# A recurrent layer and a mixture of experts on eight cores: one more group of down projections in high and low parts

## The chip, the cores and the metric

The kernel runs on the 8 cores of one Trainium2 chip. Each core handles 512 of the 4096 tokens with all the weights, and the cores exchange nothing. The metric is the device time of the slowest core, in microseconds (us). Each core has five engines that work side by side: TensorE (PE in the rows, its weight loads PEld), VectorE (DVE), ScalarE (ACT), GpSimd (POOL) and SyncE (SP), which here only issues transfers. Each engine takes its instructions in order, and engines wait for each other on semaphores.

## The reference

The input x is normalised over its 128 features. To x are added a diagonal complex recurrence over each sequence of 256 steps (with a skip term `inputs * D_skip`), and a mixture of 64 experts of which 8 are used per token, plus a shared expert:

```python
xn = _layernorm(x, axis=-1)
Bu = jnp.einsum('hd,btd->bth', B_norm, xn)            # B_norm, diag_lambda complex
h  = diag_lambda * h + bu_t                           # a scan over t
lru = jnp.einsum('bth,dh->btd', hs, C_complex).real + xn * D_skip
...
expert_out = silu(xn @ gw.T) * (xn @ uw.T) @ dw.T     # for each of 64 experts, I = 88
routed = jnp.einsum('eth,te->th', expert_out, rw)     # rw: weights of the 8 chosen experts
shared = silu(xn @ Sg.T) * (xn @ Su.T) @ Sd.T         # hidden size 176
out = x + lru + routed + shared
```

## The kernel before

**Units and groups.** The hidden columns of all experts are cut into U = 46 units. Units 0 and 1 are the shared expert; the others hold 128 hidden columns each and come in 11 groups of four, so that group 1 is units 6 to 9, group 2 is units 10 to 13 and group 4 is units 18 to 21. For a unit TensorE computes the gate (into a bank `p_g` or `p_s`) and the up (`p_u`), ScalarE applies silu (`silu`), VectorE multiplies the up by the routing weight (`up`) and then by the gate (`product`), which gives `hid`, and TensorE adds the unit's down projection into `p_y` (`down`). The downs trail: after the gate and up of unit 14 stands the down of unit 10.

**High and low parts.** A float32 product is made of three cheaper passes (`three_passes`): high weight by high data, low weight by high data, high weight by low data. The high part is a rounded copy, made by ScalarE (`block_hi` for a block of weights, `hi` for a unit's `hid`); the low part is the difference, made by GpSimd (`block_lo`, and `lo` for `hid`), or for the units in `DVE_LO` by VectorE (`unit_lo`). Units in `FULL` (groups in `FULL_GROUPS`) have their down as one matmul of full float32 instead and need no parts of `hid`. A weight block has the number 3 * group + kind (0 gate, 1 up, 2 down): block 5 is the down of group 1, block 8 that of group 2, blocks 9 and 10 are gate and up of group 3.

**What sets the order.** Every engine's program is written out by a loop over the units, with tables that say at which unit a further step stands: `SLOT_OF` for blocks, `HIGH_SLOT` and `LOW_SLOT` for transfers that GpSimd issues, `NEGATE_SLOT`, `between` and `recurrence`. Groups 4 to 9 get their parts by transfers: `high_part` loads the weights, ScalarE negates them (`negate`), and `low_part` loads them again and adds them to the negated ones. The gate of unit 18 waits for the low part of group 4. On GpSimd a turn of the loop is:

```python
for u in range(EARLY, U - GU):
    if u in LOW_SLOT:
        low_part(LOW_SLOT[u])
    if u in HIGH_SLOT:
        high_part(HIGH_SLOT[u])
    if u in POOL_LO:
        lo(u)
    for b in slot_blocks(u):
        block_lo(b)
    if u in between:
        between[u]()
```

On ScalarE a unit's `hi` stands three units behind its silu (two from unit 16 on): `hi(9)` follows `silu(12)`. `down(u)` waits for the low part of `hid` ahead of its first pass. `carry` is the skip term, x times `D_skip` plus the residual; its result is read at the very end. `gamma` is three small steps of GpSimd behind `block_lo(8)`.

Of the kernel before, what the change touches and what calls it, by code (L numbers as in the profile page):

```python
# [55 lines left out]
def build(nc, x_tok, x_feat, small, shared_down, lru_mats, routed, out):  # L56
# [3 lines left out]
    PG = E // NG  # L60
    R = P // E
    GROUPS, _, KINDS, GU, _ = routed.shape
    SH = shared_down.shape[0]
    SC = shared_down.shape[1]
    SEQ = 256
    NSEQ = T // SEQ
    U = SC + GROUPS * GU
    W = GU * P
    BLOCKS = GROUPS * KINDS
# [7 lines left out]

    HI_TRAIL = ((16, 3), (U, 2))
    DOWN_TRAIL = ((7, 7), (10, 6), (11, 5), (15, 4), (40, 5), (U, 4))
    FULL_GROUPS = (0, 1, GROUPS - 1)  # L80
    SUMMED_GROUPS = range(4, GROUPS - 1)
    W_RING = 5
    RAW_RING = 4
# [4 lines left out]
    with ctx:  # L88
# [93 lines left out]
        FOUR_GATES = 16  # L182
# [55 lines left out]
        def rows(u):  # L238
            return P if u >= SC else SH
# [38 lines left out]

        FULL = [u for u in range(U) if u < SC or (u - SC) // GU in FULL_GROUPS]
        SPLIT = [u for u in range(U) if u not in FULL]  # L280
        HEAD_BLOCKS = [0, 1, 3, 4, 6, 7]
        SLOT_OF = {9: 7, 10: 8, 8: 9, 11: 10, BLOCKS - 3: U - 10, BLOCKS - 2: U - 9}
        HIGH_SLOT = {5: 4, 9: 5} | {GU * i - 12: i for i in SUMMED_GROUPS[2:]}
        NEGATE_SLOT = {11: 4} | {GU * i - 6: i for i in SUMMED_GROUPS[1:]}
        LOW_SLOT = {10: 4} | {GU * i - 7: i for i in SUMMED_GROUPS[1:]}
        LATER_BLOCKS = sorted(SLOT_OF, key=SLOT_OF.get)
        BLOCK_ORDER = HEAD_BLOCKS + LATER_BLOCKS

        DVE_LO = [u for u in SPLIT if u >= FOUR_GATES and u % 2 == 0]
        POOL_LO = [u for u in SPLIT if u not in DVE_LO]  # L290

        def slot_blocks(u):
            return [b for b in LATER_BLOCKS if SLOT_OF[b] == u]

# [12 lines left out]
        def wait_lo(eng, u):  # L307
            if u in DVE_LO:
                eng.wait_ge(lo_dve, DVE_LO.index(u) + 1)
            else:  # L310
                eng.wait_ge(lo_ready, POOL_LO.index(u) + 1)
# [10 lines left out]
        def wait_up(eng, u):  # L322
            eng.wait_ge(up_ready, u - EARLY + 1)

        def wait_place_free(eng, u):

            v = u - RING
            if v in FULL:
                eng.wait_ge(y_done, v + 1)
            else:  # L330
                wait_lo(eng, v)

        def wait_bank_free(eng, u, bank):
# [6 lines left out]
            if bank == UP_BANK[v]:  # L340
# [3 lines left out]
                else:  # L344
                    wait_up(eng, v)
            elif v in DVE_LO:
                wait_lo(eng, v)
# [5 lines left out]
        def trailing(u, trail):  # L353

            def upto(v):
                return v - next(n for until, n in trail if v < until)

            return [v for v in range(upto(u - 1) + 1, upto(u) + 1) if v >= 0]
# [7 lines left out]
        def hid_place(u):  # L366

            if u < EARLY:
                return early_silus[u][0:rows(u), :]
            return banks[GATE_BANK[u]][:, :] if u in DVE_LO else hid[:, u % RING, :]  # L370

# [202 lines left out]
        def _(act):  # L574
            act.preload_act_table(ACT.Sigmoid)

            def block_hi(b):
                act.wait_ge((first_loaded, first_loaded, first_down_loaded)[b] if b < KINDS else raw_loaded[b // KINDS],
                            16)
                wait_part_free(act, b)  # L580
                act.copy(block_part(b, 0), raw_block(b)).then_inc(w_hi_ready, 1)  # L581
# [13 lines left out]
            def negate(i):  # L595

                act.wait_ge(high_loaded[i], 16)
                act.activation(group_parts(i, 1), group_parts(i, 0).bitcast(F32), ACT.Copy, scale=-1.0).then_inc(
                    negated, 1)

            def drive_out(k):

                act.wait_ge(drive_ready, k + 1)
                act.copy((IM, RE)[k], p_s[:, :]).then_inc(drive_moved, 1)

            def silu(u):
                act.wait_ge(g_ready, u + 1)
                gate = banks[GATE_BANK[u]][0:rows(u), :]

                act.activation(early_silus[u][0:rows(u), :] if u < EARLY else gate, gate, ACT.Silu).then_inc(  # L610
                    silu_ready, 1)

            def up_out(u):
                act.wait_ge(u_ready, u + 1)
                act.copy(early_ups[u][0:rows(u), :], banks[UP_BANK[u]][0:rows(u), :]).then_inc(early_ready, 1)

            def hi(u):
                wait_hid(act, u)
                if u - RING in SPLIT:
                    act.wait_ge(y_done, u - RING + 1)  # L620
                act.copy(hid_parts[0][:, u % RING, :], hid_place(u)).then_inc(hi_ready, 1)  # L621
# [52 lines left out]
            def state_hi_im():  # L674
                state_hi(1)

            recurrence = {6: weight_out, 11: angle, 13: turns, 14: whole_turns, 23: decay_table, 18: sine, 19: cosine,
                          20: drive_tables, 38: state_hi_re, 41: state_hi_im}
            DRIVE_OUT_SLOTS = [11, 13]

            def lru_hi():
                act.wait_ge(lru_loaded, 16)
                act.copy(lru_w[0][:, :, :], raw_lru[:, :, :]).then_inc(lru_hi_ready, 1)

            head = {0: [3], 1: [4], 4: [6], 5: [7]}
            for u in range(U):
                silu(u)
                if u < EARLY:
                    up_out(u)
                for v in trailing(u, HI_TRAIL):  # L690
                    if v in SPLIT:
                        hi(v)
                if u in DRIVE_OUT_SLOTS:
                    drive_out(DRIVE_OUT_SLOTS.index(u))
                for b in head.get(u, []) + slot_blocks(u):
                    block_hi(b)
                if u in NEGATE_SLOT:
                    negate(NEGATE_SLOT[u])
                if u == 8:
                    lru_hi()  # L700
                if u in recurrence:
                    recurrence[u]()

        @block.vector
        def _(dve):
# [59 lines left out]
            def product(u):  # L765
                wait_up(dve, u)
                dve.wait_ge(silu_ready, u + 1)
                if u >= RING and u not in DVE_LO:
                    wait_place_free(dve, u)
# [98 lines left out]
            angle, turns, less = (angles[:, k, :] for k in range(3))  # L868
# [23 lines left out]
            def carry():  # L892
# [1 line left out]
                dve.scalar_tensor_tensor(carried, x_T[:, :], col_in(D_SKIP), x_res[:, :],  # L894
                                         ALU.mult, ALU.add).then_inc(carried_ready, 1)

            recurrence = {15: [(turned, "less_a")], 16: [(turned, "less_b")],
                          24: [(rotated, "in_re")], 26: [(rotated, "in_im")],
                          27: [(scan, 0, 0), (scan, 0, 1)], 28: [(scan, 1, 0)], 29: [(scan, 1, 1)],
                          35: [(rotated, "h_re")], 39: [(rotated, "h_im")], 41: [(carry,)]}  # L900
            for u in range(EARLY, U):
                up(u)
                for f, *k in recurrence.get(u, []):
# [214 lines left out]
```

## Time and profile before

| | |
|---|---|
| median of 3 runs | 128.83 us (128.71 to 128.96) |
| the profiled execution | 128.71 us |
| its span on the slowest core (core 0) | 126.8 us, so 1.9 us lie around it |
| spans of the cores | 113.3 to 126.8 us |
| busy on core 0 | PE 123.0 us (97%), DVE 87.8 (69%), POOL 77.1 (61%), ACT 69.8 (55%) |

The span runs from the first to the last instruction of a core. Busy time of TensorE is modelled, because its matmuls overlap; starts of instructions are what to count by. Idle time of an engine counts only where the engine that sets the end waits for it.

### The profile page before, as it was taken

Reading aid. Unit: us, or ns where it says so; the run is one execution under the profiler, and the core shown is the slowest. Engines: PE = TensorE matmul, PEld = TensorE weight load, DVE = VectorE, ACT = ScalarE, POOL = GpSimd, SP = SyncE. Lnnn points to the kernel's source line nnn. Section 1 sums busy time; section 2 is a strip of 40 time slices with the busy share of each in tenths; the row PEclk is TensorE's granted clock in tenths of the full one; section 3 lists DMA queues with packets and bytes.
Section 4 is the critical chain, followed back from the end, with each engine's and each line's share of the span. In section 5 each row is a group of like instructions: output and inputs, shape, how many; then the busy total and the mean of one; then the engine's idle time right before and its main releaser. Section 6 shows DMA issues by size and latency. Waiting matters only on the chain.

```text
span 126.8 us, 1507 instructions; the slowest of 8 cores (113.3 to 126.8 us)
## 1 busy us (share of the span) xinstructions
PE 123.0 (97%) x456; PEld 94.3 (74%) x456; DVE 87.8 (69%) x176; ACT 69.8 (55%) x122; POOL 77.1 (61%) x83
## 2 busy tenths in 40 slices
PE   6999999999999999999999999999999999999991
PEld 2387887666666688888888888888888888888770
DVE  1758983996314467686687799986699698895422
ACT  4069996343172897698675665665347643733000
POOL 3458899985722769975497780473844978741000
PEclk9999988888888888888888888888888888888887
DMA  3999930007195927768979929918400000000002
GB/s 59 187 337 323 334 110 0 5 0 225 39 330 171 178 50 246 122 137 161 242 145 227 204 31 256 209 22 149 100 0 0 0 0 0 0 0 0 0 0 83
DMA packets 3706, 14.84 MB, mean 117 GB/s; under 512 B 411, under 2 KB 1139, under 8 KB 3699
## 3 DMA queue, kind: packets, MB, share of 16 engines
q0 software_dynamic: 1728, 9.44, 33.1%
q1 hardware_dynamic: 1971, 5.32, 14.4%
q8 instruction: 3, 0.05, 0.2%
q14 instruction: 4, 0.03, 0.1%
HBM read 14.49 MB, written 0.26 MB: 116 GB/s over the span
## 4 chain that ended last, share of the span: by engine, by line
PE 97%; DVE 1%; issue 0%
PE p_y L985 10%; PE p_u L949 9%; PE p_u L951 9%; PE p_u L950 9%; PE p_g L950 8%; PE p_g L951 8%; PE p_g L949 8%; PE p_y L951 7%; PE p_y L950 7%; PE p_y L949 7%; PE p_y L929 4%; PE p_s L951 2%; PE p_s L950 2%; PE p_s L949 2%; PE p_s L1027 1%; PE p_g L1001 0%
## 5 line engine op out<-in xcount | busy, mean ns | idle before, releaser
L755 DVE TENSOR_TENSOR up_w<-p_u,weight_T 128x512 f32<-128x512 f32 x41 | 28.1, 686 | 16.6 <-PE p_u L951 13.3
L610 ACT ACTIVATE p_g<-p_g 128x512 f32<-128x512 f32 x34 | 19.9, 586 | 35.0 <-PE p_g L951 34.9
L502 POOL TENSOR_TENSOR hid_lo<-hid,hid_hi 128x512 fp32r<-128x512 f32 x19 | 25.4, 1369 | 19.4 <-ACT hid_hi L621 19.3
L949 PE MATMUL p_u<-x_hi,w_hi 128*128 128x512 f32 x44 | 19.1, 434 | 0.0
L951 PE MATMUL p_u<-x_lo,w_hi 128*128 128x512 f32 x44 | 19.0, 432 | 0.0
L950 PE MATMUL p_u<-x_hi,w_lo 128*128 128x512 f32 x44 | 19.0, 431 | 0.0
L949 PE MATMUL p_g<-x_hi,w_hi 128*128 128x512 f32 x37 | 18.8, 509 | 0.0
L458 POOL TENSOR_TENSOR w_lo<-raw_w,w_hi 128x512 fp32r<-128x512 f32 x12 | 15.8, 1327 | 1.3 <-ACT w_hi L581 1.3
L951 PE MATMUL p_g<-x_lo,w_hi 128*128 128x512 f32 x37 | 15.9, 430 | 0.0
L950 PE MATMUL p_g<-x_hi,w_lo 128*128 128x512 f32 x37 | 15.9, 430 | 0.0
L864 DVE TENSOR_TENSOR hid_lo<-p_g,hid_hi 128x512 fp32r<-128x512 f32 x13 | 8.9, 685 | 9.2 <-ACT hid_hi L621 9.2
L770 DVE TENSOR_TENSOR hid<-p_g,up_w 128x512 f32<-128x512 f32 x20 | 13.8, 689 | 0.9 <-PE p_y L985 0.4
L949 PE MATMUL p_y<-hid_hi,w_hi 128*128 128x512 f32 x32 | 13.9, 434 | 0.0
L950 PE MATMUL p_y<-hid_hi,w_lo 128*128 128x512 f32 x32 | 13.9, 433 | 0.0
L951 PE MATMUL p_y<-hid_lo,w_hi 128*128 128x512 f32 x32 | 13.9, 433 | 0.0
L985 PE MATMUL p_y<-hid,raw_w 128*128 128x512 f32 x20 | 12.0, 697 | 0.0
L621 ACT CAST hid_hi<-hid 128x512 fp32r<-128x512 f32 x19 | 11.5, 612 | 0.0
L951 PEld LDWEIGHTS p_u<-x_lo,w_hi 128*128 128x128 f32 x44 | 9.5, 217 | 1.9
L950 PEld LDWEIGHTS p_u<-x_hi,w_lo 128*128 128x128 f32 x44 | 9.6, 217 | 1.9
L949 PEld LDWEIGHTS p_u<-x_hi,w_hi 128*128 128x128 f32 x44 | 9.5, 216 | 1.9
L949 PEld LDWEIGHTS p_g<-x_hi,w_hi 128*128 128x128 f32 x37 | 8.0, 216 | 3.2 <-issue 1.2
L950 PEld LDWEIGHTS p_g<-x_hi,w_lo 128*128 128x128 f32 x37 | 8.0, 217 | 3.2 <-issue 1.8
(171 smaller groups left out, 214.7 us busy)
## 6 DMA issues: line engine op xcount, KB each, us to landing
w_hi<-routed POOLq DMA_DIRECT2D x6, 768.0 KB, 6.4
w_lo<-routed POOLq DMA_DIRECT2D x6, 768.0 KB, 8.9
raw_w<-routed SPq DMA_DIRECT2D x4, 768.0 KB, 8.9
raw_w<-routed SPq DMA_DIRECT2D x1, 512.0 KB, 6.0
x_in<-x_tok SPq DMA_DIRECT2D x2, 128.0 KB, 2.7
raw_w<-routed SPq DMA_DIRECT2D x1, 256.0 KB, 8.1
raw_lru<-lru_mats SPq DMA_DIRECT2D x1, 256.0 KB, 8.2
x_res<-x_feat SPq DMA_DIRECT2D x1, 256.0 KB, 11.9
```

The lines of the kernel that those rows point to most:

```text
L458: pool.tensor_tensor(block_part(b, 1), raw_block(b), block_part(b, 0).bitcast(F32), ALU.subtract).then_inc(w_lo_ready, 1)
L502: pool.tensor_tensor(hid_parts[1][:, u % RING, :], hid[:, u % RING, :], hid_parts[0][:, u % RING, :].bitcast(F32), ALU.subtract).then_inc( ...
L610: act.activation(early_silus[u][0:rows(u), :] if u < EARLY else gate, gate, ACT.Silu).then_inc(silu_ready, 1)
L621: act.copy(hid_parts[0][:, u % RING, :], hid_place(u)).then_inc(hi_ready, 1)
L755: dve.tensor_tensor(up_w[:, u % UP_RING, :], banks[UP_BANK[u]][:, :], weight_T[:, :], ALU.mult).then_inc(up_ready, 1)
L770: dve.tensor_tensor(hid_place(u), banks[GATE_BANK[u]][:, :], up_w[:, u % UP_RING, :], ALU.mult).then_inc(hid_ready, 1)
L864: dve.tensor_tensor(hid_parts[1][:, u % RING, :], hid_place(u), hid_parts[0][:, u % RING, :].bitcast(F32), ALU.subtract).then_inc(lo_dve, 1)
L929: pe.matmul(p_y[:, :], zeros[:, 0:P], zeros[:, :], start=True, stop=True)
L949: pe.matmul(out_, w_hi, m_hi, start=start, stop=False)
L950: pe.matmul(out_, w_lo, m_hi, start=False, stop=False)
L951: return pe.matmul(out_, w_hi, m_lo, start=False, stop=stop)
L985: pe.matmul(p_y[:, :], full_down(u), hid_place(u), start=first, stop=last).then_inc(y_done, 1)
```

## The change

Group 1 leaves `FULL_GROUPS`, so the downs of units 6 to 9 are made in three passes from high and low parts. That needs block 5 in parts (its cast and its difference stand at unit 6), and `hi` and `lo` of units 6 to 9. `weight_out`, a copy of the routing weights out of PSUM by ScalarE, keeps its place ahead of the new cast. Units 28 and 32 leave `DVE_LO`: GpSimd makes the low parts of their `hid`, and VectorE writes their `hid` to SBUF instead of PSUM. The skip term moves on VectorE from unit 41 to unit 12.

```diff
-    FULL_GROUPS = (0, 1, GROUPS - 1)
+    FULL_GROUPS = (0, GROUPS - 1)
...
-        SLOT_OF = {9: 7, 10: 8, 8: 9, 11: 10, BLOCKS - 3: U - 10, BLOCKS - 2: U - 9}
+        SLOT_OF = {5: 6, 9: 7, 10: 8, 8: 9, 11: 10, BLOCKS - 3: U - 10, BLOCKS - 2: U - 9}
...
-        DVE_LO = [u for u in SPLIT if u >= FOUR_GATES and u % 2 == 0]
+        DVE_LO = [u for u in SPLIT if u >= FOUR_GATES and u % 2 == 0 and u not in (28, 32)]
...
-            recurrence = {6: weight_out, 11: angle, 13: turns, 14: whole_turns, 23: decay_table, 18: sine, 19: cosine,
+            recurrence = {11: angle, 13: turns, 14: whole_turns, 23: decay_table, 18: sine, 19: cosine,
...
+                if u == 6:
+                    weight_out()
                 for b in head.get(u, []) + slot_blocks(u):
                     block_hi(b)
...
-            recurrence = {15: [(turned, "less_a")], 16: [(turned, "less_b")],
+            recurrence = {12: [(carry,)], 15: [(turned, "less_a")], 16: [(turned, "less_b")],
...
-                          35: [(rotated, "h_re")], 39: [(rotated, "h_im")], 41: [(carry,)]}
+                          35: [(rotated, "h_re")], 39: [(rotated, "h_im")]}
```

On GpSimd, from the step that makes the low part of the recurrence's weights on, the queue changes as follows (`hid_lo` is `lo`, `w_lo<-raw_w` is `block_lo`, `DMA w_hi` is `high_part`; the second DMA here is that of group 5):

```order
 L474 TENSOR_TENSOR lru_w_lo<-raw_lru,lru_w_hi 128x512
 L465 DMA w_hi<-routed 128x1536
-L458 TENSOR_TENSOR w_lo<-raw_w,w_hi 128x512 x2
+L502 TENSOR_TENSOR hid_lo<-hid,hid_hi 128x512
+L458 TENSOR_TENSOR w_lo<-raw_w,w_hi 128x512
+L502 TENSOR_TENSOR hid_lo<-hid,hid_hi 128x512
+L458 TENSOR_TENSOR w_lo<-raw_w,w_hi 128x512
+L502 TENSOR_TENSOR hid_lo<-hid,hid_hi 128x512
+L458 TENSOR_TENSOR w_lo<-raw_w,w_hi 128x512
 L465 DMA w_hi<-routed 128x1536
+L502 TENSOR_TENSOR hid_lo<-hid,hid_hi 128x512
 L458 TENSOR_TENSOR w_lo<-raw_w,w_hi 128x512
```

Five steps come in (four low parts of `hid` and block 5), and they stand between and ahead of blocks 9, 10 and 8, the issue for group 5 and all that follows: `gamma`, the issue of the low part of group 4, and `lo(10)`.

On TensorE, the down of unit 9, the gate and up of unit 14 and the start of the down of unit 10 stood before as these rows, with the semaphores that each waits for:

```order
L985 MATMUL p_y<-hid,raw_w 128x512 [waits hid_ready]
L949 MATMUL p_g<-x_hi,w_hi 128x512 [waits hid_ready,w_lo_ready]
L950 MATMUL p_g<-x_hi,w_lo 128x512
L951 MATMUL p_g<-x_lo,w_hi 128x512
L949 MATMUL p_u<-x_hi,w_hi 128x512 [waits up_ready,w_lo_ready]
L950 MATMUL p_u<-x_hi,w_lo 128x512
L951 MATMUL p_u<-x_lo,w_hi 128x512
L949 MATMUL p_y<-hid_hi,w_hi 128x512 [waits lo_ready,w_lo_ready]
```

The same place in the changed kernel, whose lines are numbered two higher:

```order
L951 MATMUL p_y<-hid_hi,w_hi 128x512 [waits lo_ready]
L952 MATMUL p_y<-hid_hi,w_lo 128x512
L953 MATMUL p_y<-hid_lo,w_hi 128x512
L951 MATMUL p_g<-x_hi,w_hi 128x512 [waits hid_ready,w_lo_ready]
L952 MATMUL p_g<-x_hi,w_lo 128x512
L953 MATMUL p_g<-x_lo,w_hi 128x512
L951 MATMUL p_u<-x_hi,w_hi 128x512 [waits up_ready,w_lo_ready]
L952 MATMUL p_u<-x_hi,w_lo 128x512
L953 MATMUL p_u<-x_lo,w_hi 128x512
L951 MATMUL p_y<-hid_hi,w_hi 128x512 [waits lo_ready,w_lo_ready]
```

The down of unit 9 (and so with units 6 to 8) is now three passes that wait for GpSimd's low part (`lo_ready`), where one matmul waited for VectorE's product; the down of unit 10 waits as before.

On VectorE, around unit 12 (`up_w` is `up`, `hid<-p_g,up_w` is `product`, `early_up<-x_T` is `carry`), the changed kernel has:

```order
L757 TENSOR_TENSOR up_w<-p_u,weight_T 128x512
L896 SCALAR_TENSOR_TENSOR early_up<-x_T,small_in,x_res 128x512
L772 TENSOR_TENSOR hid<-p_g,up_w 128x512
L757 TENSOR_TENSOR up_w<-p_u,weight_T 128x512
L772 TENSOR_TENSOR hid<-p_g,up_w 128x512
```

In the kernel before it stood at unit 41, and nothing stood between up and product of unit 12:

```order
L755 TENSOR_TENSOR up_w<-p_u,weight_T 128x512
L894 SCALAR_TENSOR_TENSOR early_up<-x_T,small_in,x_res 128x512
L770 TENSOR_TENSOR hid<-p_g,up_w 128x512
L864 TENSOR_TENSOR hid_lo<-p_g,hid_hi 128x512
L755 TENSOR_TENSOR up_w<-p_u,weight_T 128x512
```

The skip term has moved 29 units up the queue, to a place behind the up of unit 12 and ahead of its product.

## Rows read from the trace of the kernel before

**Rows 1.** Cores: span and mean granted TensorE clock of each.

```profile
core 0: 126.8 us, clock 0.833
...
core 5: 116.4 us, clock 1.000
```

**Rows 2.** Windows, core 0: busy PE, PEld, DVE, ACT, POOL; granted clock; DMA.

```profile
10.00:14.00 4.00, 4.00 (x19) 3.02 (x17) 3.73 (x23) 3.97 (x8) 3.50 (x7) 1.00 1.05 319
...
40.00:60.00 20.00, 20.00 (x76) 16.21 (x75) 12.66 (x20) 15.66 (x29) 14.70 (x14) 0.81 0.69 142
```

**Rows 3.** Chain that ended last, core 0: start, length, engine, tile, line.

```profile
38.24 1.05 PE p_y L985 x2
```

**Rows 4.** Timeline of TensorE, core 0: start, length, instruction.

```profile
41.48 1.22 PE L985 MATMUL p_y<-hid,raw_w 128*128 128x512 f32 x2
...
44.10 0.43 PE L949 MATMUL p_y<-hid_hi,w_hi 128*128 128x512 f32 x1
...
44.89 0.43 PE L949 MATMUL p_g<-x_hi,w_hi 128*128 128x512 f32 x1
...
51.20 0.43 PE L949 MATMUL p_g<-x_hi,w_hi 128*128 128x512 f32 x1
```

**Rows 5.** Timeline of ScalarE, core 0 (in brackets: idle before, releaser).

```profile
35.65 0.59 ACT L604 COPY lru<-p_s 128x512 f32<-128x512 f32 x1 [2.04 <-PE p_s L951]
...
37.91 0.59 ACT L610 ACTIVATE p_g<-p_g 128x512 f32<-128x512 f32 x1
40.90 0.58 ACT L610 ACTIVATE p_g<-p_g 128x512 f32<-128x512 f32 x1 [2.40 <-PE p_g L951]
41.39 0.61 ACT L621 CAST hid_hi<-hid 128x512 fp32r<-128x512 f32 x1
```

**Rows 6.** Timeline of GpSimd, core 0.

```profile
33.12 1.29 POOL L458 TENSOR_TENSOR w_lo<-raw_w,w_hi 128x512 fp32r<-128x512 f32 x1
...
34.97 0.58 POOL L453 TENSOR_TENSOR cols<-cols 128x1 f32<-128x1 f32 x1
37.92 0.95 POOL L470 DMA_DIRECT2D w_lo<-routed  x1 [2.37 <-ACT w_lo L598]
42.09 1.27 POOL L502 TENSOR_TENSOR hid_lo<-hid,hid_hi 128x512 fp32r<-128x512 f32 x1 [3.22 <-ACT hid_hi L621]
43.34 1.27 POOL L458 TENSOR_TENSOR w_lo<-raw_w,w_hi 128x512 fp32r<-128x512 f32 x1
...
48.90 0.89 POOL L470 DMA_DIRECT2D w_lo<-routed  x1
49.53 4.05 POOL L502 TENSOR_TENSOR hid_lo<-hid,hid_hi 128x512 fp32r<-128x512 f32 x3
...
83.32 0.89 POOL L470 DMA_DIRECT2D w_lo<-routed  x1 [2.66 <-ACT w_lo L598]
```

**Rows 7.** Timelines of VectorE and GpSimd, core 0, around the skip term and unit 12.

```profile
38.37 0.69 DVE L755 TENSOR_TENSOR up_w<-p_u,weight_T 128x512 f32<-128x512 f32 x1 [3.05 <-PE p_u L951]
...
108.22 0.69 DVE L755 TENSOR_TENSOR up_w<-p_u,weight_T 128x512 f32<-128x512 f32 x1 [0.85 <-PE p_u L951]
108.83 1.52 DVE L894 SCALAR_TENSOR_TENSOR early_up<-x_T,small_in,x_res 128x512 f32<-128x512 f32 x1
...
109.75 1.75 POOL L549 TENSOR_TENSOR state_lo<-lru,state_hi 128x512 fp32r<-128x512 f32 x1
```

**Rows 8.** Low-part transfers, core 0: all six, then that of group 4 alone.

```profile
DMA to landing us min/median/max: 7.6/8.9/11.0
...
w_lo<-routed POOLq DMA_DIRECT2D x1, 768.0 KB, 9.0
```

**Rows 9.** Timeline of TensorE, core 5, at a stall.

```profile
68.60 0.50 PE L949 MATMUL p_g<-x_hi,w_hi 128*128 128x512 f32 x1 [1.41 <-DVE hid_lo L864]
68.94 0.40 PE L950 MATMUL p_g<-x_hi,w_lo 128*128 128x512 f32 x1
69.17 0.40 PE L951 MATMUL p_g<-x_lo,w_hi 128*128 128x512 f32 x1
```

## The prediction, made before the result was known

> **What bounds the kernel now.** I read the cores first, then TensorE by stretches, then the chain that ended last, and then the timelines of the engines around the edit. The cores show two kinds: four of the eight (0, 1, 6 and 7) have a span of 126.1 to 126.8 us at a mean granted clock of 0.83, the other four 113.3 to 116.4 us at 1.00; a row of each kind stands in [rows 1]. The slowest core is one of the slow-clocked four, so core 0 sets the time and the others have 10 us to spare. In core 0's stretches the clock is 1.00 between 10 and 14 us and 0.81 between 40 and 60 us, of the upper level of 2.4 GHz, and TensorE is busy for every microsecond of either [rows 2]. So from about 15 us on TensorE never waits on this core: matmul time taken out is time won, and any wait put into it is time lost, one for one. All else only has to arrive in time. The sum is made against the profiled execution, 128.71 us with a span of 126.8; the median of the runs is 128.83, so 0.1 us more.
>
> **What is taken out.** A down in full float32 holds TensorE for 1.05 us, which the chain shows for unit 8 [rows 3]. A down in three passes holds it for 44.89 - 44.10 = 0.79 us [rows 4]. Each of the four downs of group 1 therefore saves 0.26 us, together 1.05 us. If nothing waited, the time would be 128.71 - 1.05 = 127.66 us, and TensorE would come to the down of unit 10 not at 44.10 but at 43.05 us.
>
> **What is put in, and who waits.** Five steps of GpSimd come in ahead of `lo(10)`: four low parts of `hid` and the low part of block 5. One such step takes 43.34 - 42.09 = 1.25 us [rows 6], so 6.25 us of work enter a stretch in which GpSimd waits for others. What matters is that the fourth, `lo(9)`, can't start early: it waits for `hi(9)`, which follows `silu(12)` on ScalarE, and behind it in the queue stand `block_lo(8)`, `gamma`, the issue of the low part of group 4, and `lo(10)`, for which the down of unit 10 waits. In the kernel before that whole row but `lo(10)` was done by then. I add it up in times of the trace.
>
> ScalarE's copy of the drive out of PSUM waits for TensorE until 35.65, and `silu(12)` at 37.91 is the third step right behind it [rows 5]. The down of unit 6 alone lies ahead of that drive, so these come 0.26 earlier: `silu(12)` at 37.65. A cast stands 41.39 - 40.90 = 0.49 behind its silu and takes 0.61 [rows 5], and GpSimd takes over 42.09 - 42.00 = 0.09 later [rows 5, 6]: `lo(9)` is ready to start at 38.84.
>
> At that point stands the moved skip term. The up of unit 12 starts when TensorE lets it, 38.37 less the two downs saved by then, 37.85; the skip term follows 0.61 later [rows 7], at 38.46, and the next step would follow another 0.61 later. At its old place it took 1.52 us beside GpSimd's work, and the GpSimd step behind it 1.75 instead of 1.29 [rows 7]: the two engines keep each other out. The skip term starts first here, so I let GpSimd wait until 39.05: 0.2 us. The bounds are 0, if it is through by then, and 0.46 (1.75 - 1.29), if it falls between two GpSimd steps.
>
> From 39.05: `lo(9)` 1.25; `block_lo(8)` and `gamma` together 34.97 + 0.58 - 33.12 = 2.43; the issue of the low part 49.53 - 48.90 = 0.63 until the next step starts; `lo(10)` itself 1.27 [rows 6]. It ends at 44.63, and with the same 0.09 TensorE goes on at 44.72. That is 1.67 us after it came, where before it found `lo(10)` done (42.09 + 1.27 = 43.36 against 44.10). The issue's own length is 0.95 [rows 6], which is its upper bound, 0.3 more; I take 0.63, because no wait stands ahead of it here, as at 48.90. A restart costs a little more: at a stall of core 5 the second pass came 0.34 after the first, where the next one came 0.23 later [rows 9], so 0.1 us.
>
> The sum: -1.05 + 1.67 + 0.1 = **+0.7 us, 128.71 + 0.7 = 129.4 us**, which is 0.6 us or 0.45% above the median. With the bounds (skip term -0.2 to +0.25, issue 0 to +0.3, restart 0 to 0.1, hand-overs 0.1 either way) it lies between 129.0 and 130.0.
>
> The Trainium skill (SBUF — State Buffer, section "SBUF: two separate sides") says that VectorE with two SBUF inputs and GpSimd hold a shared port pair in turn, each for its whole instruction, whoever starts first. The rows of the old place look like that, and by the rule the order of the two at 38.5 to 38.8 decides: if GpSimd came first, the skip term would fall between two of its steps, which is the upper bound above.
>
> **What costs nothing.** The other three new downs: unit 9's is the nearest, since TensorE comes to it at 41.48 - 0.79 = 40.69 [rows 4] and `lo(9)` is there at 39.05 + 1.27 + 0.09 = 40.41; units 6 to 8 have more, by the same addition. This cover is 0.3 us, and if it goes, the wait moves there from unit 10 and isn't added. The new casts (five of about 0.5 us) lie in ScalarE's waits for gates, of 2.04 and 2.40 us [rows 5]. The low parts of units 28 and 32: GpSimd waited 2.66 us for the last negation [rows 6], and the first fits in there at 1.25; the other lies in a later gap of the same kind, and both are wanted only five units later. Without that cover it would be 1.25 us. The 0.6 us that VectorE wins at each, and the skip term's old place, win nothing, since TensorE waited for neither.
>
> **What comes late next.** The low part of group 4 is issued not at 37.92 but at 42.73, and the gate of unit 18 waits for it. TensorE came to that gate 51.20 - 44.10 = 7.10 after the down of unit 10 [rows 4]; from 44.72 with the restart that is 51.92, 9.2 us after the issue. The same transfer landed after 9.0, the six between 7.6 and 11.0 [rows 8]. I take 9.0 and no wait, because the transfer ahead of it in the queue, of group 5, is some 6 us older here, much as it was before.
>
> **Rivals.** *The low part lands late.* At 11.0 the gate of unit 18 waits another 1.8 us: 131.2 us. For it: the spread of the six [rows 8]. Against: the two longest were issued right behind another transfer, and this one isn't.
>
> *GpSimd is in time*, the other side: `lo(10)` is there when TensorE comes, and the time is 127.7 us. It decides from a point where the row of steps from `lo(9)` on is 1.0 us shorter than my sum, since faster than 0.2% (0.26 us, about what a measurement of this kernel tells from no change) needs a wait below 0.7. Against it: every step stands in rows, and GpSimd's don't shrink. For it: only that hand-overs and the ScalarE end could come earlier than a chain of starts tells. A wait between 0.7 and 1.2 us would be no change.
>
> *The clock comes back.* After a stall TensorE might be granted 1.00 again on the slow-clocked cores. A pass takes 0.26 at 0.81 and 0.23 at 1.00 [rows 3, 9] (1.05 is four of them), so about 24 passes at 1.00 pay the 0.7 us back; up to the end, some 300 passes, it would be 9 us and a time near 120.5. No stall of a slow-clocked core stands in the trace; core 5 had 1.00 before its stall and after it, which tells nothing. The Trainium skill (TensorE: Matmul & The Clock Gate, section "Seeing it yourself") has a limit of the peak current that takes a die to 13/16 and holds while the load lasts. The 0.81 agrees, the whole die doesn't: two cores of each die have it. By that rule the clock would not come back for one short wait.
>
> **Chances.** Forecast (129.0 to 130.0, likeliest 129.4) 0.60; late landing (130.0 to 131.2) 0.14; no change 0.11; GpSimd in time 0.10; clock back 0.05. Slower 0.74, same 0.11, faster 0.15. The range leaves out the two fast cases and the end of the late landing: 128.6 to 130.4 us.
>
> **What would show it.** TensorE of a slow-clocked core has one wait of 1.4 to 2.2 us ahead of the first `p_y` pass near 44 us, released by GpSimd's `hid_lo`, and almost none else; GpSimd works from about 39 to 53 us without waiting; the issue of the low part of group 4 stands near 42.7; downs of 0.79 us between 33 and 42 us. Wrong would be the forecast if that wait is missing or under 1 us, if a second wait stands at the gate of unit 18 (51 to 52 us), or if the clock column after 45 us isn't 0.81.

## The result, and the profile after

The changed kernel takes 130.84 us in the median of 12 executions (120.21 to 131.31), the kernel before on the same chip 129.20 us in the median of 13 (128.71 to 129.71). Ten of the twelve lie between 130.47 and 131.31, about 1.3% above the kernel before; the other two, at 120.21 and 120.78, are the ones in which no core's mean granted clock fell below 0.98. The ratio formed from undisturbed executions is 0.932 (0.922 to 0.943), that is faster, but it sets only those two executions against ones of the kernel before whose times, 128.71 to 129.71, are all those of an execution with cores at 0.81 (in the profiled one there were four). The experiments below run both kernels with hardly any such cores, and there the change is 2.3% slower (1.0229, 1.0163 to 1.0296). The forecast of 129.4 us, slower, missed this ratio, and the median of 130.84 is above its range of 128.6 to 130.4 too.

The profiled execution took 130.47 us. Its cores (span, mean granted clock) are again of two kinds, as in [rows 1], but at other numbers: now the cores 0, 1, 4 and 5 have the lower clock, and the four at 1.00, which were at 113.3 to 116.4 us, are at 116.8 to 116.9.

```profile
core 0: 127.8 us, clock 0.836
...
core 2: 116.8 us, clock 0.999
...
core 5: 128.7 us, clock 0.826
```

On core 0, the core of the prediction, TensorE's timeline (start, length, instruction, in brackets the idle time before and who ended it) answers to [rows 4]:

```profile
42.72 0.43 PE L953 MATMUL p_u<-x_lo,w_hi 128*128 128x512 f32 x1
45.03 0.52 PE L951 MATMUL p_y<-hid_hi,w_hi 128*128 128x512 f32 x1 [1.87 <-POOL hid_lo L502]
45.38 0.43 PE L952 MATMUL p_y<-hid_hi,w_lo 128*128 128x512 f32 x1
...
45.90 0.43 PE L951 MATMUL p_g<-x_hi,w_hi 128*128 128x512 f32 x1
...
52.20 0.43 PE L951 MATMUL p_g<-x_hi,w_hi 128*128 128x512 f32 x1
```

The wait stands where it was predicted, at the down of unit 10. Passes start 0.26 apart here, so TensorE could have gone on at 42.98 and did at 45.03: 2.05 us lost, and 0.09 more at the restart (45.38 - 45.03 - 0.26). GpSimd's row on core 0 shows why, and answers to [rows 6]:

```profile
38.79 1.48 POOL L502 TENSOR_TENSOR hid_lo<-hid,hid_hi 128x512 fp32r<-128x512 f32 x1 [1.60 <-ACT hid_hi L621]
40.24 1.28 POOL L458 TENSOR_TENSOR w_lo<-raw_w,w_hi 128x512 fp32r<-128x512 f32 x1
...
42.63 0.93 POOL L470 DMA_DIRECT2D w_lo<-routed  x1
...
43.33 1.56 POOL L502 TENSOR_TENSOR hid_lo<-hid,hid_hi 128x512 fp32r<-128x512 f32 x1
44.57 1.54 POOL L458 TENSOR_TENSOR w_lo<-raw_w,w_hi 128x512 fp32r<-128x512 f32 x1
```

This is the row that the prediction added up, `lo(9)` to `lo(10)`, within 0.3 us at each step. On core 0 it gives a span of 127.8 us in place of 126.8. The slowest core, 5, has the same wait (1.87 us by the profile, up to 44.62) and is 0.9 us slower still. Its windows (length; busy PE, PEld, DVE, ACT, POOL; granted clock; DMA share; GB/s) show where:

```profile
40.00:42.00 2.00, 2.00 (x9) 1.69 (x8) 1.38 (x2) 1.64 (x5) 1.83 (x4) 0.81 0.44 169
...
45.00:46.00 1.00, 1.00 (x4) 0.82 (x3) 0.00 (x0) 0.00 (x0) 1.00 (x2) 0.58 0.97 154
46.00:48.00 2.00, 2.00 (x6) 1.55 (x5) 0.00 (x0) 0.85 (x2) 1.46 (x2) 0.50 1.05 200
48.00:49.00 1.00, 1.00 (x4) 0.76 (x4) 0.47 (x1) 0.25 (x1) 0.66 (x1) 0.60 0.99 203
49.00:51.00 2.00, 2.00 (x9) 1.66 (x8) 2.00 (x4) 1.62 (x3) 1.91 (x3) 0.81 0.97 287
```

Between 45 and 49 us, right behind the wait, the granted clock is down to 0.50, the lower level of 1.2 GHz, and then 0.81 again. Nine passes from 45.23 to 48.91 take 3.68 us in place of 9 x 0.262 = 2.36: 1.3 us. Core 4 shows the same, cores 0 and 1 don't.

On the cores at 1.00 (here core 2) TensorE comes to the down of unit 10 3.6 us earlier than on core 0, but `lo(10)` starts only 3.1 us earlier (40.21), so the first wait is longer, and there is a second one, which the prediction did not have:

```profile
41.90 0.47 PE L951 MATMUL p_y<-hid_hi,w_hi 128*128 128x512 f32 x1 [2.35 <-POOL hid_lo L502]
...
53.65 0.50 PE L951 MATMUL p_g<-x_hi,w_hi 128*128 128x512 f32 x1 [1.04 <-DVE hid_lo L866]
```

### The profile page after: what moved, and what is told of

The parts are those of the page before. It is cut to its first block, busy times and chain, and to the rows that moved or that the text cites. A ratio compares the mean times of both kernels' runs of the same rounds, so it can differ in the third digit from the quotient of the medians.

```text
span 128.7 us, 1529 instructions; the slowest of 8 cores (116.8 to 128.7 us)
## 1 busy us (share of the span) xinstructions
PE 122.9 (95%) x460; PEld 95.3 (74%) x460; DVE 86.9 (68%) x174; ACT 72.4 (56%) x127; POOL 85.2 (66%) x90
## 4 chain that ended last, share of the span: by engine, by line
PE 85%; POOL 6%; ACT 2%; DMA 2%; DVE 1%; issue 1%
PE p_u L951 9%; PE p_u L953 9%; PE p_u L952 9%; PE p_g L951 8%; PE p_g L952 7%; PE p_g L953 7%; PE p_y L951 7%; PE p_y L953 7%; PE p_y L952 7%; PE p_y L987 7%; POOL hid_lo L502 2%; DMA x_in<-x_tok 2%; PE p_s L953 2%; PE p_s L951 2%; PE p_s L952 2%; ACT w_lo L598 1%
## 5 line engine op out<-in xcount | busy, mean ns | idle before, releaser
L502 POOL TENSOR_TENSOR hid_lo<-hid,hid_hi 128x512 fp32r<-128x512 f32 x25 | 33.5, 1342 | 19.3 <-ACT hid_hi L621 19.0
L458 POOL TENSOR_TENSOR w_lo<-raw_w,w_hi 128x512 fp32r<-128x512 f32 x13 | 17.3, 1343 | 1.6 <-ACT w_hi L581 1.6
L951 PE MATMUL p_g<-x_hi,w_hi 128*128 128x512 f32 x37 | 18.3, 493 | 0.0
L951 PE MATMUL p_y<-hid_hi,w_hi 128*128 128x512 f32 x36 | 15.7, 435 | 1.9 <-POOL hid_lo L502 1.9
L772 DVE TENSOR_TENSOR hid<-p_g,up_w 128x512 f32<-128x512 f32 x22 | 15.1, 688 | 0.9 <-PE p_y L987 0.4
L953 PE MATMUL p_y<-hid_lo,w_hi 128*128 128x512 f32 x36 | 15.8, 438 | 0.0
L952 PE MATMUL p_y<-hid_hi,w_lo 128*128 128x512 f32 x36 | 15.6, 433 | 0.0
L621 ACT CAST hid_hi<-hid 128x512 fp32r<-128x512 f32 x25 | 15.2, 611 | 0.0
L866 DVE TENSOR_TENSOR hid_lo<-p_g,hid_hi 128x512 fp32r<-128x512 f32 x11 | 7.6, 688 | 9.1 <-ACT hid_hi L621 9.1
L951 PEld LDWEIGHTS p_y<-hid_hi,w_hi 128*128 128x128 f32 x36 | 7.8, 218 | 3.9 <-issue 2.3
```

What stands on the lines that cost most here:

```text
L458: pool.tensor_tensor(block_part(b, 1), raw_block(b), block_part(b, 0).bitcast(F32), ALU.subtract).then_inc(w_lo_ready, 1)
L502: pool.tensor_tensor(hid_parts[1][:, u % RING, :], hid[:, u % RING, :], hid_parts[0][:, u % RING, :].bitcast(F32), ALU.subtract).then_inc( ...
L772: dve.tensor_tensor(hid_place(u), banks[GATE_BANK[u]][:, :], up_w[:, u % UP_RING, :], ALU.mult).then_inc(hid_ready, 1)
L866: dve.tensor_tensor(hid_parts[1][:, u % RING, :], hid_place(u), hid_parts[0][:, u % RING, :].bitcast(F32), ALU.subtract).then_inc(lo_dve, 1)
L951: pe.matmul(out_, w_hi, m_hi, start=start, stop=False)
L952: pe.matmul(out_, w_lo, m_hi, start=False, stop=False)
```

## The experiments

Three questions were open: is the 0.932 the change's doing or the clock's; what does the change cost at one clock level, and which part of it; and what is the second wait. e1 to e4, e5 to e8 and e9 to e12 ran on one chip each, three chips in all, on which cores at 0.81 for most of an execution were rare. Ratios are to the kernel before on the same chip, with their 95% interval; where an interval holds 1.02, the ratio doesn't tell whether the difference is more than 2%.

| run | median us | ratio |
|---|---|---|
| e1 the kernel before again | 117.24 | 1.003 (0.9997 to 1.0062) |
| e2 casts one unit earlier | 119.96 | 1.0295 (1.0257 to 1.0333) |
| e3 gamma earlier | 118.84 | 1.0185 (1.0149 to 1.0222) |
| e4 skip term back | 119.91 | 1.0270 (1.0237 to 1.0302) |
| e5 the change again | 121.94 | 1.0229 (1.0163 to 1.0296) |
| e6 first wait removed | 120.99 | 1.0173 (1.0125 to 1.0221) |
| e7 units 28 and 32 alone | 118.38 | 0.9943 (0.9885 to 1.0000) |
| e8 group 1 alone | 122.70 | 1.0322 (1.0255 to 1.0389) |
| e9 change, angle step earlier | 122.50 | 1.0426 (1.0361 to 1.0491) |
| e10 both waits removed | 119.53 | 1.0187 (1.0132 to 1.0243) |
| e11 the same, group 1 alone | 120.38 | 1.0246 (1.0181 to 1.0311) |
| e12 units 28 and 32 alone, again | 116.53 | 0.9936 (0.9895 to 0.9976) |

**e1, no edit.**

> The kernel before, run again as if it were a change, to see how often its cores keep a clock of 1.00. Theory A (the fall to 0.81 near 15 us comes before the two kernels differ on TensorE, so the change has no say in it): most executions at 128.7 to 129.7 us with two or more cores at a mean clock of 0.83, and about one in ten at 115 to 119 us with no core there. Theory B (the change itself keeps cores at 1.00): every execution at 128.7 to 129.7 us.

The kernel before, unchanged, took 117.24 us here; one of its 12 executions took 129.43. Two of its cores:

```profile
core 0: 113.3 us, clock 1.000
...
core 7: 114.2 us, clock 1.000
```

So without any edit it is even further below 129 us than the two executions of the changed kernel that made the ratio. Over the three chips of the experiments, 3 of 63 executions of the kernel before were above 125 us and 3 of 79 of all the edited ones. In the traces of the first chip the clock of the cores concerned falls between 14 and 17 us, in both kernels, and the first changed instruction of any engine, ScalarE's cast of block 5, comes at 20.8 on core 0 (TensorE's first, the down of unit 6, at 33.5). So the fall comes ahead of all that the change touches, and as far as these counts can tell the clock of an execution is not the change's doing.

**e5, the change again.** The changed kernel, no edit.

> The change once more, beside the kernel before on one chip, so that executions of one clock level can be set against each other. Theory A (the change has no say in the clock's level): with no core at 0.81 the kernel before takes about 117.1 us and the change about 120.2 (a wait of 2.3 us at the down of unit 10, one of 1.0 near 54 us, against 4 x 0.16 saved at the downs and some 0.8 saved by units 28 and 32), ratio about 1.027; with cores at 0.81 about 129.2 and 130.8. Theory B (the change is faster because it keeps cores at 1.00): the kernel before has cores at 0.81 in nearly all executions, the change in few.

In none of its six executions was a core's mean clock below 0.96, and 15 of the 17 of the kernel before on that chip are at 0.97 to 0.99. The ratio is 1.0229: like for like, slower. The first wait is 2.33 to 2.35 us on every core, the second 1.02 to 1.03 on four, 0.45 or 0.46 on two, and it is missing on two.

**e2, ScalarE's casts two units behind in place of three up to unit 16** (GpSimd's `lo` follows them):

```diff
-    HI_TRAIL = ((16, 3), (U, 2))
+    HI_TRAIL = ((U, 2),)
```

> The change, with the casts of hid two units behind their silu from the start, so that GpSimd can make the low parts of units 6 to 10 one unit earlier. Theory A: the wait at the down of unit 10 goes and with it the fall of the clock to 0.50; executions with cores at 0.81 take 1.05 us less than the kernel before (about 128.0 where that has 129.1, ratio 0.992). Rival: the extra work of GpSimd and ScalarE costs time elsewhere, or the wait moves to the down of another unit; then it stays at 129 us or more.

The first wait stayed, at 2.31 to 2.60 us on the eight cores, and the ratio is 1.0295. From 26 to 42 us GpSimd of core 2 is busy for 15.80 of 16.00 us. Its wait ahead of `lo(9)` was only 0.68 us in the changed kernel at 1.00; without it `lo(9)` meets the skip term and lasts 1.83 us, and `lo(10)` starts at 40.36, against 40.21 in the changed kernel. Nothing was won, because GpSimd has no time left in that stretch. What it would win at 0.81, where GpSimd waited 1.60 us there, no execution here shows.

**e3, gamma one unit earlier** (ahead of `lo(9)`'s wait):

```diff
-            between = {9: gamma, 15: clamp, ...
+            between = {8: gamma, 15: clamp, ...
```

> The change, with the three small steps of gamma on GpSimd at unit 8, where it is idle, instead of unit 9. Theory A: the wait at the down of unit 10 shrinks by the 1.15 us of gamma, from 1.87 to about 0.75, and if the length of the wait is what makes the clock fall to 0.50, that goes too: 128.9 us, no change against before within 0.2%. If a wait of any length makes the clock fall, some cores still show 0.50 behind it, and it is about 130.2 us.

TensorE of core 2:

```profile
38.36 0.50 PE L951 MATMUL p_y<-hid_hi,w_hi 128*128 128x512 f32 x1 [1.13 <-POOL hid_lo L502]
...
41.89 0.47 PE L951 MATMUL p_y<-hid_hi,w_hi 128*128 128x512 f32 x1 [1.17 <-POOL hid_lo L502]
...
53.62 0.50 PE L951 MATMUL p_g<-x_hi,w_hi 128*128 128x512 f32 x1 [1.03 <-DVE hid_lo L866]
```

The wait of 2.35 is split over units 9 and 10, 2.30 in all: GpSimd's work was only reordered. Yet 118.84 us is the best median of e2, e3 and e4, and its interval lies below theirs. In the five executions without cores at 0.81 no core's mean clock is below 0.997, where the profiled executions of e2 and e4 have cores at 0.985 or 0.986, with a stretch at 0.50 behind the wait. On a core that stays at 1.00 the split wins nothing (core 2 has a span of 116.7 us here and 116.8 in the changed kernel). So two short waits cost less than one long one here by the clock that stays up.

**e4, the skip term back at unit 41** (`12: [(carry,)]` out, `41: [(carry,)]` in).

> The change without its move of the skip term, which stays at unit 41. Theory A: the low part of unit 9 on GpSimd takes 1.28 instead of 1.48 us, the wait at the down of unit 10 is 0.2 us shorter (about 1.67), and the time 0.2 us less than with the change. Rival: the skip term plays no part in the wait, which stays 1.87 us.

The wait is 2.34 to 2.37 us, as with it at unit 12, and the ratio (1.0270) can't be told from that of the change (1.0229, on another chip): at 1.00 the moved skip term is not a cause.

**e7 and e8, the change taken apart.** e7 is the kernel before with one line of the change, e8 the changed kernel without it and with the skip term at unit 41:

```diff
-        DVE_LO = [u for u in SPLIT if u >= FOUR_GATES and u % 2 == 0]
+        DVE_LO = [u for u in SPLIT if u >= FOUR_GATES and u % 2 == 0 and u not in (28, 32)]
```

> The kernel before with one part of the change, the low parts of units 28 and 32 on GpSimd. Theory A: the wait of TensorE for VectorE's low part near 75 us, which stands on cores at 1.00 alone, goes, and takes 0.5 to 0.8 us with it: 116.4 us against 117.1 (ratio 0.995). At 0.81 no change, as the prediction had it. Rival: no change at either level.

> The kernel before with one part of the change, the downs of group 1 in high and low parts (units 28 and 32 and the skip term as before). Theory A: the wait at the down of unit 10 is there, so at 1.00 it takes as long as the change or up to 0.8 us longer (120.2 to 121 us), at 0.81 0.2 us less than the change. Rival: the other two parts share in the loss, and it stands clearly under the change.

Group 1 alone is at 1.0322, above the whole change: it carries the loss. Units 28 and 32 seem to give some 0.7 us back (122.70 against 121.94, though the two intervals overlap), and they win as much alone (0.9943). In e1 every core has this one wait after 30 us (core 2, TensorE), for VectorE's low part, and in e7 no core has it:

```profile
75.65 0.50 PE L949 MATMUL p_g<-x_hi,w_hi 128*128 128x512 f32 x1 [0.44 <-DVE hid_lo L864]
```

**e6, the first wait removed:** e2's and e4's edits together, and gamma at unit 12.

> The change with the casts one unit earlier, gamma at unit 12 instead of 9 and the skip term back at unit 41, so that the queue of GpSimd ahead of the low part of unit 10 is shorter by 1.15 and 0.5 us. Theory A: at 1.00 the wait of 2.35 us goes down to 0.1 to 0.3 and one of about 0.6 appears at the gate of unit 18; about 116.2 us where the kernel before has 117.1 (ratio 0.992). At 0.81 no wait, and 1.05 us less than the kernel before (ratio 0.992). No core shows 0.50. Rival (GpSimd's extra work costs wherever it stands): 118 us or more at 1.00.

The first wait went to 0 to 0.62 us, and a larger second one came, 1.85 to 2.24 us on every core. Core 0's timelines, TensorE first, then VectorE (line 875 is the angles' step, both operands in SBUF), then GpSimd:

```profile
54.02 0.50 PE L951 MATMUL p_g<-x_hi,w_hi 128*128 128x512 f32 x1 [2.23 <-DVE hid_lo L866]
```

```profile
46.57 4.87 DVE L875 SCALAR_TENSOR_TENSOR angles<-angles 128x256 f32<-128x256 f32 x1
...
53.28 0.68 DVE L866 TENSOR_TENSOR hid_lo<-p_g,hid_hi 128x512 fp32r<-128x512 f32 x1
```

```profile
47.11 4.04 POOL L502 TENSOR_TENSOR hid_lo<-hid,hid_hi 128x512 fp32r<-128x512 f32 x3
```

The kernel before (e1, core 2; VectorE, then GpSimd) has the same step ahead of the same three low parts:

```profile
44.02 0.45 DVE L873 SCALAR_TENSOR_TENSOR angles<-angles 128x256 f32<-128x256 f32 x1
```

```profile
44.77 4.06 POOL L502 TENSOR_TENSOR hid_lo<-hid,hid_hi 128x512 fp32r<-128x512 f32 x3
```

A step of 0.45 us lasts 4.87, and ends 0.3 us after GpSimd's row (46.57 + 4.87 = 51.44 against 47.11 + 4.04 = 51.15). It waited for all three low parts, not for one. GpSimd's low part reads two operands in SBUF as well. The Trainium skill (SBUF — State Buffer, section "SBUF: two separate sides") says that VectorE with two SBUF inputs and GpSimd take a shared port pair in turn, and that whoever starts first keeps it for the whole instruction. The rows agree on who keeps whom out, but here it is a whole row of instructions in place of one. In the changed kernel's own cores at 1.00 (core 2) the step took 3.57 us at 47.50, and that is its second wait.

Not every row shuts the step out to its end. On core 4 of the changed kernel the same step meets the same three low parts (VectorE, then GpSimd), takes 1.18 us and ends at 51.62, while GpSimd's row goes on to 54.00:

```profile
50.44 1.18 DVE L875 SCALAR_TENSOR_TENSOR angles<-angles 128x256 f32<-128x256 f32 x1
```

```profile
50.05 3.95 POOL L502 TENSOR_TENSOR hid_lo<-hid,hid_hi 128x512 fp32r<-128x512 f32 x3 [0.17 <-ACT hid_hi L621]
```

The two cases differ in how the row starts. In e6 the row's first step starts before the issue ahead of it has ended (at 47.11, the issue at 46.43 lasting 0.91), and VectorE's step, begun while the issue ran, got in neither before the row nor during it. On core 4 a gap of 0.17 us lies between the issue and the row. All 14 traces here divide in this way: of VectorE's angle and rotation steps that start beside a GpSimd step with another one directly behind it, 45 stood beside a row that starts without a gap behind an issue, and waited for the row's end; 234 stood beside another row, and were through after one step of it. No run changed the issue alone, so why it matters is not shown.

**e9, the change with that step one unit earlier,** ahead of GpSimd's row:

```diff
-            recurrence = {12: [(carry,)], 15: [(turned, "less_a")], 16: [(turned, "less_b")],
+            recurrence = {12: [(carry,)], 15: [(turned, "less_a"), (turned, "less_b")],
```

> The changed kernel with one edit: VectorE's second step of the angles (less_b, line 875) runs at unit 15, right behind the first, in place of unit 16. In the run of the change at the full clock that step took 3.56 us, all the time in which GpSimd had three low parts in a row (4.03 us), where the kernel before has it in 0.45 us, ahead of them; VectorE's low part of unit 16 was late by it, and TensorE waited 1.03 us for it at the gate of unit 20. Theory A (the two engines keep each other out while both have two operands in SBUF, and the order decides who is late): with the step ahead of GpSimd's row it takes under 1.5 us, the second wait is under 0.2 us, the first (2.35 us at the second half's pass with low hidden parts of unit 10) stays, and the ratio to the kernel before is 1.0 us better than the 1.023 of the change: 1.012 to 1.017. Theory B (the second wait is only what the first left behind, VectorE's work being pushed back by 2.35 us whatever the order): the second wait stays at 0.5 to 1.0 us and the ratio at 1.02 or above.

The outcome differs from core to core. VectorE's two steps, on core 1 and on core 0:

```profile
45.95 1.23 DVE L875 SCALAR_TENSOR_TENSOR angles<-angles 128x256 f32<-128x256 f32 x2
```

```profile
45.60 4.82 DVE L875 SCALAR_TENSOR_TENSOR angles<-angles 128x256 f32<-128x256 f32 x2
```

Cores 1 to 4 got them through in 1.2 us, have no second wait, and spans of 116.5 to 117.2 us. Cores 0, 5, 6 and 7 needed 4.7 to 4.8, TensorE waited 1.99 to 2.12 us at a gate between 51 and 52.5 us, and their spans are 119.6 to 121.1. The slowest core is the time: 1.0426, worse than the change. The expected gain failed; the mechanism did not, since the same edit shows both outcomes. On cores 0, 5 and 6 the clock had stayed at 1.00 behind the first wait, and VectorE's two steps met GpSimd's rows. On cores 1 to 4 it was 0.50 between 44 and 45 us, the casts came later, and GpSimd's row of three started 0.45 us after it was free, behind VectorE's steps. Core 7 had 0.50 too and still met a row, so the clock alone doesn't decide.

**e10 and e11, both waits removed:** e6's kernel with e9's edit, and the same with units 28 and 32 on VectorE.

> The kernel with GpSimd two units behind throughout, gamma at unit 12 and the skip term at unit 41, which had cut the first wait to 0 to 0.6 us and then waited 1.9 to 2.2 us at the gate of unit 20, and now with VectorE's step less_b at unit 15 too. Theory A (the loss is the two waits and what the clock does behind them; four downs of three passes are 0.70 us each in place of 0.86 us, the row at the full clock): no wait above 0.7 us, no stretch at the granted clock of 0.50 after 30 us, and 0.64 us from the downs and 0.7 us from units 28 and 32 less at most 0.6 us of wait: 0.988 to 0.996 of the kernel before. Theory B (parts for group 1 cost elsewhere, by the added casts, weight halves and their routing, and the waits only show it): a wait comes up at another place, the ratio stays at 1.01 or above.

> As the kernel with both waits removed, but units 28 and 32 with VectorE as before: what group 1's downs on parts give by themselves. Theory A: 0.64 us from four downs less at most 0.6 us of wait, 0.994 to 1.001 of the kernel before, and the wait near 75 us (0.44 us at the gate, for VectorE's low part) is there again. Theory B: 1.015 or above, that is as much above the kernel with units 28 and 32 moved as in the two runs of the change with and without them (0.8 us).

The second wait was gone on every core, the first was 0.96 to 1.03 us, and no clock fell to 0.50; yet 1.0187. On cores 1, 2, 5 and 6 the spans are 113.7 to 114.6 us, as in e1 (113.3 to 114.2). On cores 0, 3, 4 and 7 they are 117.1 to 118.2, because the next step of VectorE with two SBUF operands (line 883, `rotated`) fell into GpSimd's row. Core 0's (VectorE, then GpSimd), and below them core 2's VectorE:

```profile
64.78 3.13 DVE L883 TENSOR_TENSOR lru<-lru 128x512 f32<-128x512 f32 x1
```

```profile
64.73 1.38 POOL L502 TENSOR_TENSOR hid_lo<-hid,hid_hi 128x512 fp32r<-128x512 f32 x1
65.98 1.38 POOL L516 TENSOR_TENSOR lru<-lru,gnsin_t 128x512 f32<-128x512 f32 x1
```

```profile
62.48 1.06 DVE L883 TENSOR_TENSOR lru<-lru 128x512 f32<-128x512 f32 x1
```

TensorE of those cores then waits 1.44 to 1.66 us near 70 us and 0.55 near 75. What sorts the cores stands one link further up. GpSimd's row comes late where its issue waits for ScalarE's negation (`negate`), and that waits for a weight transfer to land. ScalarE on core 0 and on core 2:

```profile
59.63 1.49 ACT L598 ACTIVATE w_lo<-w_hi 128x1536 fp32r<-128x1536 f32 x1 [1.93 <-DMA w_hi<-routed]
```

```profile
57.10 1.49 ACT L598 ACTIVATE w_lo<-w_hi 128x1536 fp32r<-128x1536 f32 x1
```

This wait is 1.29 to 1.98 us on cores 0, 3, 4 and 7 and at most 0.16 on the other four. In e11 it is 1.51 to 2.23 us on cores 1, 3 and 6, which have the stall near 70 us, and at most 0.84 on the others, which don't. So e11 shows the same split (1.0246), and on each of its cores the wait of 0.40 to 0.46 us that units 28 and 32 had removed is back. Even a core without the stall, as core 2 in e10, only has the span of the kernel before: the first wait of 1 us eats what the downs and units 28 and 32 save.

The stall was already in the kernel before, on one core: that of core 5 at 68.60 in [rows 9] stands behind the same step at 3.14 us, with 1.24 us of ScalarE's wait for the transfer. How common it is was not traced; but on the chips of e1 to e4 and e9 to e12, 13 of 45 executions of the kernel before without cores at 0.81 have a core of 116 us or more beside others near 114.

**e12, e7 again** (units 28 and 32 alone).

> The kernel before with the low parts of units 28 and 32 on GpSimd and nothing else, again, on the same chip as the kernels with the waits removed: 0.994 of the kernel before if the first result (0.9943, 0.9885 to 1.0000) holds, 1.000 if it was chance. Theory A then has the kernel with both waits removed 0 to 0.6% under this one, Theory B has it 1.5% or more above.

0.9936, on another chip, with an interval that leaves 1 out: of all that ran, this one line is the version that beats both kernels, by 0.6% the one and, by e5's ratio, some 3% the other. At 0.81 no execution of it was seen.

## Why the prediction was wrong, point by point

- **The first step that failed: "core 0 sets the time and the others have 10 us to spare".** Cores at 0.81 are not a property of the kernel. In the changed kernel's 12 executions they were pairs (0 and 1, 2 and 3, and so on), 21 of 48 pairs, in two executions none; elsewhere they were rare. I read one profiled execution as if every one had such cores, and gave the other clock level a chance only as something that a wait would bring back. The measured 0.932 hangs on that. The median of 130.84 hangs on two terms of the sum, which the next two points name. The Trainium skill (TensorE: Matmul & The Clock Gate, section "Seeing it yourself") has a peak-current limit that takes a whole die to 13/16; the level of 0.81 agrees, the pairs of cores differ, and here the measurement decides.
- **The wait at unit 10: right in place and cause, 0.4 us too small.** Predicted 1.67, lost 2.05. TensorE came when predicted (42.98 against 43.05), the issue stood at 42.63 (42.73), and `lo(10)` started at 43.33 (43.36). The mis-sized term is the issue with the step behind it, taken as 0.63 + 1.27: `lo(10)` lasted 1.56 us. It starts before the issue has ended (42.63 + 0.93 = 43.56) and ends 1.33 us behind that end, where the same core's steps with no issue straight ahead and no skip term beside them take 1.27 to 1.29. So the issue's own length, the prediction's upper bound for it, was the right value. The three low parts of 4.05 us in [rows 6] stand straight behind an issue too; with a gap of 0.45 us between, three last 3.80 (e9, core 1). The restart was 0.09, predicted 0.1.
- **The clock behind the wait, the second step that failed: put at nothing.** It cost 1.3 us on core 5. Core 0, without it, ends at 127.8 us where the sum had 127.5 (126.8 + 0.7); core 5, with it, at 128.7, and that takes the time out of the range. The trace of before has no wait over 1.41 us after 14 us, and none after that on a core at 0.81, so it could not show it; I had a chance for a clock that rises behind a wait and nothing for one that falls.
- **The downs: right.** Unit 9's starts at 40.62 (predicted 40.69) without a wait at 0.81.
- **The skip term's 0.2 us: right in size.** `lo(9)` started at 38.79 beside it, and the next step 1.45 us later instead of 1.25; `block_lo(8)` followed at 40.24, predicted 40.30. At 1.00 the skip term was through before `lo(9)`, so e4 moved nothing.
- **Low part of group 4 in time: right.** The gate of unit 18 started at 52.20, 7.17 after the down of unit 10, against 7.10 before.
- **Units 28 and 32 "win nothing": wrong at 1.00.** 0.6%, twice. "TensorE waited for neither" held for the core that I read, not for those at 1.00.
- **The rivals.** In the profiled execution the clock did not come back on any core after its wait: 0.81 before, 0.81 or 0.50 and then 0.81 after. The low part was not late. GpSimd was not in time.

What stays open: whether the change alters how often a core falls to 0.81 (by their times 13 of 13 executions against 10 of 12 on the first chip, which can't tell), and what e2, e6 or e10 would do on a core at 0.81.

## What to carry to other kernels

Before an edit is priced on the slowest core, ask whether the clock that makes it the slowest belongs to the kernel or to that execution, and price it at both levels: a wait for an engine whose pace doesn't follow TensorE's clock grows as TensorE gets faster (1.87 us at 0.81, 2.35 at 1.00). When an engine's queue is filled until it has no gaps, look for the steps of the other engine that needed those gaps. Whether such a step gets through becomes a matter of a few tenths of a microsecond, decided on each core by when a transfer lands or how the clock stood, and the slowest of eight pays.

## What was not expected of the hardware

- After waits of 1.9 to 2.6 us the granted clock was 0.50 for some microseconds on some cores and not on others with the same wait (in e6 on cores 1 to 4 after 2.07 to 2.24 us, not on core 0 after 2.23); after the split waits of e3 (at most 1.17 us each) on none, and on none after the waits of 1.44 to 1.66 us in e10.
- In the traces of e5 to e8 all cores were below 1.00 for a while early on (0.84 to 0.92 in the mean from 14 to 30 us) and came back to 1.00 without any wait of TensorE: core 4 in e7 has the two rows below. A clock below 1.00 is not always for the rest of an execution.

```profile
14.00:30.00 16.00, 16.00 (x58) 11.53 (x57) 13.13 (x40) 10.69 (x22) 15.51 (x14) 0.85 0.19 64
30.00:113.00 83.00, 83.00 (x350) 64.57 (x348) 65.13 (x96) 51.89 (x90) 56.76 (x51) 1.00 0.54 124
```

- A VectorE step with two SBUF operands that is 0.45 us long lasted 3.5 to 4.9 us beside a row of GpSimd steps that starts without a gap behind an issue, and one of 0.68 us lasted 3.1; beside a row that starts behind a gap it was through after one step (1.18 us on core 4 of the changed kernel).
- A GpSimd step that starts straight behind an issue took 1.56 us, where others on the same core took 1.27 to 1.29.
